# Padding two small matmuls of an attention kernel to the full array

## The diff under test

`block_top` gets 128 columns in place of 64, of which the upper 64 stay zero, so that the gather writes 128 rows of `max_ps`. `neg_f`, `neg_parts`, `own_f` and `neg_spread` get 128 partitions in place of 64. The upper 64 rows of `own_f` are zero, so the upper rows of `neg_spread` are too, and the spreading matmul adds 128 rows in place of 64.

```diff
--- before.py
+++ after.py
@@ -127,11 +127,11 @@
 
 
         blocks = sb("blocks", [P, NB, BK], fp32)
-        block_top = sb("block_top", [P, 2, BK], fp32)
-        neg_f = sb("neg_f", [2 * BK, BK], fp32)
-        neg_parts = sb("neg_parts", [2 * BK, BK], fp32r)
-        own_f = sb("own_f", [2 * BK, NB], fp32)
-        neg_spread = xt_hi[1][0:2 * BK, 0:KH, :].rearrange("p k (f i) -> p (k f) i", i=BK)
+        block_top = sb("block_top", [P, P // BK, BK], fp32)
+        neg_f = sb("neg_f", [P, BK], fp32)
+        neg_parts = sb("neg_parts", [P, BK], fp32r)
+        own_f = sb("own_f", [P, NB], fp32)
+        neg_spread = xt_hi[1][:, 0:KH, :].rearrange("p k (f i) -> p (k f) i", i=BK)
 
         inv_sum = sb("inv_sum", [P, TPU], fp32)
 
@@ -325,7 +325,8 @@
         def _(pool):
             nc.gpsimd.memset(ident[:, :], 0.0).then_inc(s_ident, 1)
             nc.gpsimd.memset(block_top[:, :, :], 0.0).then_inc(s_ident, 1)
-            pool.wait_ge(s_ident, 2)
+            nc.gpsimd.memset(own_f[:, :], 0.0).then_inc(s_ident, 1)
+            pool.wait_ge(s_ident, 3)
             nc.gpsimd.affine_select(out=ident[:, :], in_=ident[:, :], compare_op=ALU.not_equal, fill=1.0,
                                     base=0, pattern=[[-1, P]], channel_multiplier=1).then_inc(s_ident, 1)
 
@@ -519,7 +520,7 @@
             def spread_max(u):
 
                 dve.wait_ge(s_max_ps, u + 1)
-                nc.vector.tensor_reduce(neg_f[:, :], max_ps[0:2 * BK, 0:P].rearrange("p (k i) -> p i k", i=BK), AX.X,
+                nc.vector.tensor_reduce(neg_f[:, :], max_ps[:, 0:P].rearrange("p (k i) -> p i k", i=BK), AX.X,
                                         ALU.max, negate=True).then_inc(s_turn, 1)
                 dve.wait_ge(s_turn, turns(u) + 4)
                 nc.vector.tensor_copy(neg_parts[:, :], neg_f[:, :]).then_inc(s_turn, 1)
@@ -528,8 +529,8 @@
                 nc.vector.tensor_tensor(low, neg_f[BK:2 * BK, :], read(low), ALU.subtract).then_inc(s_turn, 1)
                 dve.wait_ge(s_turn, turns(u) + 6)
                 nc.vector.tensor_tensor(
-                    neg_spread, read(neg_parts[:, :]).rearrange("p (a i) -> p a i", a=1).to_broadcast([2 * BK, NB, BK]),
-                    own_f[:, :].rearrange("p (f a) -> p f a", a=1).to_broadcast([2 * BK, NB, BK]),
+                    neg_spread, read(neg_parts[:, :]).rearrange("p (a i) -> p a i", a=1).to_broadcast([P, NB, BK]),
+                    own_f[:, :].rearrange("p (f a) -> p f a", a=1).to_broadcast([P, NB, BK]),
                     ALU.mult).then_inc(s_turn, 1)
 
             def keep_row(u):
@@ -609,7 +610,7 @@
             for h in range(2):
                 x_low(0, h)
 
-            dve.wait_ge(s_ident, 3)
+            dve.wait_ge(s_ident, 4)
             nc.vector.tensor_scalar(ones_r[:, :], ident[:, 0:1], 0.0, 1.0, ALU.mult, ALU.add).then_inc(s_own, 1)
             for r in (0, BK):
                 nc.vector.tensor_copy(own_f[r:r + BK, :], ident[r:r + BK, r:r + NB]).then_inc(s_own, 1)
@@ -746,13 +747,13 @@
             def gather_max(u):
 
                 pe.wait_ge(s_turn, turns(u) + 3)
-                nc.tensor.matmul(max_ps[0:2 * BK, 0:P], block_top[:, :, :].rearrange("p a f -> p (a f)"), ident[:, :],
+                nc.tensor.matmul(max_ps[:, 0:P], block_top[:, :, :].rearrange("p a f -> p (a f)"), ident[:, :],
                                  start=True, stop=True).then_inc(s_max_ps, 1)
 
             def spread_row(u):
 
                 pe.wait_ge(s_turn, turns(u) + 7)
-                nc.tensor.matmul(max_ps[:, :], ones_r[0:2 * BK, :].to_broadcast([2 * BK, P]),
+                nc.tensor.matmul(max_ps[:, :], ones_r[:, :].to_broadcast([P, P]),
                                  neg_spread.rearrange("p f i -> p (f i)"), start=True, stop=True).then_inc(s_row_ps, 1)
 
             def fold_sums(u):
```

## The program it belongs to

```python
def reference(x, wq, bq, wk, bk, wv, bv, wo, bo):        # x: (8, 32, 64, 512) float32
    q = (x @ wq + bq).reshape(b, n, REDUCED)              # n = 2048, REDUCED = 64
    k = (x @ wk + bk).reshape(b, n, REDUCED)
    v = (x @ wv + bv).reshape(b, n, w)                    # w = 512
    energy = jnp.einsum('bnr,bmr->bnm', q, k)
    attn = jax.nn.softmax(energy, axis=-1)
    out = jnp.einsum('bnm,bmd->bnd', attn, v).reshape(b, c, h, w)
    out = out @ wo + bo
    return out + x
```

## Baseline

| | before |
|---|---|
| time, median of 3 runs | 302.98 us (301.7 to 303.06) |
| profiled execution, its own time | 302.58 us |
| span in the profile, slowest core (core 0) | 300.8 us |
| spans of all cores | 294.8 to 300.8 us |
| mean granted TensorE clock, core 0; core 4 (294.8 us) | 0.977; 0.999 |
| TensorE busy | 288.6 us (96%) |
| VectorE busy | 246.0 us (82%) |
| ScalarE busy | 142.9 us (48%) |
| GpSimd busy | 35.1 us (12%) |
| TensorE's share of the chain that ended last | 75% |
| VectorE's share of it | 14% |
| granted clock on core 0, 86.9 to 92.5 us; 96 to 300 us | 0.50; 1.00 |

### Its profile

One profiled execution on the slowest core, in us unless ns is written; L12 is line 12 of the kernel. 1 busy time (PEld: TensorE's weight loads), 2 busy tenths in 40 slices (PEclk: granted clock), 3 DMA queues, 4 the chain that ended last, 5 costly groups with the idle time before them and its releaser, 6 DMA issues.

```text
span 300.8 us, 3775 instructions; the slowest of 8 cores (294.8 to 300.8 us)
## 1 busy us (share of the span) xinstructions
PE 288.6 (96%) x1313; PEld 237.3 (79%) x1313; DVE 246.0 (82%) x399; ACT 142.9 (48%) x263; POOL 35.1 (12%) x30
## 2 busy tenths in 40 slices
PE   7959999999959999999999999999999999999994
PEld 6748888888847888878888887888888788888883
DVE  2578577759876999898999999999999999866754
ACT  3444665657405655534454653445475333444320
POOL 1074000000870000000008000001700000000000
PEclk9996999999978999999999999999999999999999
DMA  6804921221000000000250000024000002000005
GB/s 181 221 18 137 284 76 65 72 72 69 0 0 0 0 2 1 0 0 2 94 186 0 3 0 0 0 107 174 1 2 0 1 0 120 23 0 2 0 0 139
DMA packets 5154, 15.44 MB, mean 51 GB/s; under 512 B 784, under 2 KB 1808, under 8 KB 4240
## 3 DMA queue, kind: packets, MB, share of 16 engines
q1 hardware_dynamic: 5136, 15.21, 15.6%
HBM read 11.01 MB, written 4.19 MB: 51 GB/s over the span
## 4 chain that ended last, share of the span: by engine, by line
PE 75%; DVE 14%; issue 4%; DMA 3%; SPq 2%; ACT 1%; DVEq 0%
PE o_ps L768 16%; PE o_ps L774 15%; PE o_ps L769 15%; PE o_ps L693 5%; PE o_ps L694 4%; PE o_ps L695 4%; PE s_ps L743 4%; PE s_ps L742 4%; DVE key_max L508 3%; DMA bkq<-in_bkq_dram 3%; DVE key_sum L570 2%; DVE prob_lo L556 2%; DVE xt_lo L478 1%; PE max_ps L693 1%; PE max_ps L695 1%
## 5 line engine op out<-in xcount | busy, mean ns | idle before, releaser
L768 PE MATMUL o_ps<-v_hi,prob_hi 128*128 128x512 f32 (+1 forms) x172 | 66.5, 387 | 0.0
L769 PE MATMUL o_ps<-v_lo,prob_hi 128*128 128x512 f32 (+1 forms) x172 | 65.3, 383 | 0.0
L408 ACT ACTIVATE prob_hi<-prob 128x512 fp32r<-128x512 f32 x43 | 27.2, 633 | 61.9 <-PE o_ps L774 35.8
L774 PE MATMUL o_ps<-v_hi,prob_lo 128*128 128x512 f32 (+1 forms) x172 | 46.4, 383 | 0.0
L508 DVE TENSOR_TENSOR key_max<-ring,key_max 128x512 f32<-128x512 f32 x56 | 42.5, 759 | 2.6 <-DVE key_max L508 0.5
L351 POOL TENSOR_TENSOR xnat<-xnat,bias_row 128x512 f32<-128x512 f32 x16 | 25.3, 1612 | 164.8 <-DMA xnat<-in_x_dram 115.0
L556 DVE TENSOR_TENSOR prob_lo<-prob,prob_hi 128x512 fp32r<-128x512 f32 x43 | 31.7, 736 | 8.4 <-ACT prob L409 8.4
L768 PEld LDWEIGHTS o_ps<-v_hi,prob_hi 128*128 128x128 f32 x172 | 32.3, 188 | 7.0 <-issue 0.8
L400 ACT COPY ring<-s_ps 128x512 f32<-128x512 f32 x64 | 34.9, 580 | 5.3 <-PE s_ps L743 4.5
L769 PEld LDWEIGHTS o_ps<-v_lo,prob_hi 128*128 128x128 f32 x172 | 32.3, 188 | 6.1
L774 PEld LDWEIGHTS o_ps<-v_hi,prob_lo 128*128 128x128 f32 x172 | 31.7, 188 | 6.0
(11 more groups left out here) (133 smaller groups left out, 453.4 us busy)
## 6 DMA issues: line engine op xcount, KB each, us to landing
xt_in<-in_xT_dram SPq DMA_DIRECT2D x8, 512.0 KB, 4.0
xnat<-in_x_dram SPq DMA_DIRECT2D x4, 1024.0 KB, 6.0
out_dram<-xnat SPq DMA_DIRECT2D x3, 1024.0 KB, 4.2
ring<-in_wo_dram SPq DMA_DIRECT2D x4, 256.0 KB, 6.0
ring<-in_wvT_dram SPq DMA_DIRECT2D x3, 256.0 KB, 6.3
out_dram<-xnat SPq DMA_DIRECT2D x3, 256.0 KB, 3.3
ring<-in_wvT_dram SPq DMA_DIRECT2D x2, 128.0 KB, 2.9
prob<-in_wkq_dram SPq DMA_DIRECT2D x1, 256.0 KB, 8.1
```

The costliest lines, as they stand in the source:

```text
L408: nc.scalar.activation(prob_hi[i][:, :], prob[i][:, :], ACT.Exp).then_inc(s_prob_hi, 1)
L768: nc.tensor.matmul(ps[:, cols], hi, v_hi[:, m, cols], start=m == 0, stop=False)
L769: nc.tensor.matmul(ps[:, cols], hi, v_lo[:, m, cols], start=False, stop=False)
L774: mm = nc.tensor.matmul(ps[:, cols], lo, v_hi[:, m, cols], start=False, stop=m == NT - 1)
```

## Timing with the edit

Faster: a run takes 0.53% less time than it did.

The changed kernel takes 300.84 us (median of 8 runs) against 302.46 us before (8 runs measured beside them). The ratio is 0.9947, with a 95% interval of 0.9929 to 0.9966: about 1.6 us less. The medians of this document count, and the ratios leave out, the executions in which one die ran at a lower clock: one on either side here (316.8 us after, 318.3 us before), and three of the 14 with the spreading row alone padded (317.5 to 336.1 us). The profiled execution took 301.97 us; the span of its slowest core (core 5) is 300.2 us, and the eight cores lie between 295.0 and 300.2 us.

A forecast was written before the change was run, and what follows sets the result against it. The prediction took TensorE to bound the kernel where the change acts. It summed 2 x 0.62 for the first two units and 2 x 0.30 for the last two to 1.8 us less: 301.2 us, range 299.9 to 302.7.

The forecast's parts named there:

- TensorE bounds the kernel where the change acts: Around the two small matmuls: TensorE is busy 96% of the span, with a matmul every 0.227 us.
- a unit gives 0.62 us: Query unit, taken for the first two: 0.09 + 0.15 at the gather, 0.08 + 0.30 at the spreading row.
- not 0.24: At the gather: 0.09 us to gain ahead of it and 0.15 us behind it.
- 0.10 us off for the 128 columns: Behind the gather: only 0.15 of 0.25 us counted, as the gather moves 128 columns and the fold 16.
- not 0.38: At the spreading row: 0.08 us to gain ahead of it and 0.30 us behind it.
- such a wait in the last two units only: Spreading matmul waits for VectorE's spread tile (0.51 us at 187.65); a TensorE that comes earlier only waits longer.
- the 0.30 us behind the spreading row: Spreading row to second full matmul behind: 0.76 us where two steps would be 0.455; 0.30 us to gain.
- The additions cost nothing: VectorE's operations get more partitions, not more elements in each; one more memset runs on GpSimd, 12% busy.
- The clock as the way to the other side: Half-clock stretch around the first gather 3 us longer, gain fails: 1.5 us lost, 304.6 us; slower by over 0.5%: 0.06.

## Looking back

### Why the prediction was right, and the term in it that was off

The main cause of the measured outcome: between matmuls with weights of 128 rows and 128 columns, a matmul of a smaller shape costs TensorE time on the way there and back. At full clock that was 0.34 us at a gather with 64 columns of weights (from the last full matmul ahead to the second full one behind 1.02 us, which became 0.68) and 0.39 us at a spreading row with 64 rows (1.08 us, which became 0.69 when that row alone was padded). The padding takes these borders away, and nothing else got measurably slower. That it is the border, and not the narrow matmul in itself, was shown by issuing each twice in a row: the second narrow one added 0.23 us for the spreading row and 0.22 us for the gather, the second wide one 0.24 and 0.22 us. That TensorE runs empty at these borders is the reading of its weight loads: the load of a narrow spreading row started only with its matmul, 0.35 us after the load before it had ended and with nothing that held it, where that of a padded row started 0.22 us ahead. The array itself has no row in the trace. The Trainium skill, page "TensorEngine Tiling (Array Packing)", section "Key Properties", states that changing the tiling mode drains TensorE. If 64 rows or 64 columns of weights count as another mode, the traces here agree, with 0.34 and 0.39 us for a way there and back.

Point by point:

- *TensorE bounds the kernel where the change acts, so what it saves there is saved from the end.* Right. Between two of these places TensorE took 47.17 us before and after, so what was won at one place was neither lost nor multiplied behind it, and the mean span over all runs and cores fell by 1.5 us (298.58 to 297.04).
- *Where TensorE alone sets the time, a unit gives 0.62 us.* The second unit gave 0.61 us, the first 0.52 us on a core that ran it at full clock in both profiles; there the gather itself waits for VectorE, so nothing is won ahead of it. That the second unit's sum agrees is luck in part, as two errors cancel. The gather gave 0.34 us and not 0.24: the prediction took 0.10 us off for the 128 columns that it moves, and there was no such cost, as its 0.68 us are also those of the fold of the sums, a full-shape matmul that moves 16. The spreading row gave 0.28 us in the whole change and not 0.38, though padded alone it gave 0.39. With the gather padded too, TensorE reaches the row 0.34 us earlier, ahead of VectorE's tile, and the row's weight load waits for it; the prediction expected such a wait in the last two units only.
- *In the last two units only the 0.30 us behind the spreading row stay, since it waits for VectorE.* The wait was foreseen rightly: with the gather alone padded, the third unit took 5.22 us against 5.23 before, from the four full matmuls ahead of the gather to the second one behind the spreading row, and the idle time of the row's weight load, ended by VectorE's tile, grew from 0.51 to 0.85 us. The size was off, and this is the term of the sum that was mis-sized: these units gave 0.19 and 0.15 us, not 0.30 each. The 0.30 us assumed that a padded row is followed at the normal pace of 0.23 us. But a row whose tile comes late also gets its weights late, and padded it is followed after 0.34 us (187.09 to 187.43), so 0.11 of the 0.30 us were not won. With that row alone padded and its tile there in time, the step was 0.23.
- *The additions cost nothing.* VectorE's spread operation took 0.69 us on 128 partitions and 0.68 on 64; GpSimd's busy time went from 35.1 to 36.0 us.
- *The clock as the way to the other side.* It did not come: the mean granted clock over all runs and cores was 0.989 before and 0.990 after. (The time given for it, 304.6 us, should be 304.5: 1.5 us on top of 302.98.)

The sum of the places is 0.52 + 0.61 + 0.19 + 0.15 = 1.47 us, where the forecast was 1.8 and the measured gain 1.6 (300.84 against 302.46 us; ratio 0.9947, 0.9929 to 0.9966). What stays open is the 0.1 us between the places and the median, which is within the interval, and what the first unit gives at half clock, where the clock came back at another time in each profile.

### What to carry to other kernels

A small matmul between full ones is judged by the start of the second matmul behind it against a neighbour of full shape, not by its own duration. If it stands alone in a stream that TensorE bounds, zeros up to 128 rows and 128 columns take off all but its own steps (a second padded spreading row added 0.24 us). If it can't be padded, put narrow ones of one shape next to each other, so that they share one way there and back. Then ask what it waits for: of 0.34 us saved ahead of a tile that VectorE delivers late, none was left behind it.

### What the runs showed of the hardware that was not expected

Both directions of narrowness cost about the same in this stream: 64 columns of float32 weights 0.34 us, 64 rows of fp32r weights 0.39 us, at full clock. And a wait has a tail: a full-shape spreading row that gets its tile in time is followed after 0.23 us (134.07 to 134.30, with that row alone padded), one that waited for it after 0.34 us (187.09 to 187.43 in the whole change). The kernel's wait stands ahead of the weight load as well as of the matmul, so the load can't run ahead either. The tail is there even where the timeline shows no idle time at the matmul, as its weight load was the one that waited. From the timeline of the changed kernel, second unit, the weight load (PEld):

```profile
134.87 0.18 PEld L756 LDWEIGHTS max_ps<-xt_hi,ones_r 128*128 128x128 f32 x1 [0.27 <-DVE xt_hi L531]
```

The load starts together with its matmul; in the kernel with only the spreading row padded it started 0.22 us ahead (133.85, matmul at 134.07). So part of the 0.34 us that the gather wins is lost at the next tile even in a unit where no wait of the matmul itself is seen: the second unit won 0.34 us with the gather alone padded and 0.39 with the row alone, and 0.61 with both.
